# Attention over 32 pairs: three search banks in rotation, values two steps behind, pairs written out

**Profile.** One profiled execution on the slowest core, in us unless ns is written; L12 is line 12 of the kernel. 1 busy time (PEld: TensorE's weight loads), 2 busy tenths in 40 slices (PEclk: granted clock), 3 DMA queues, 4 the chain that ended last, 5 costly groups with the idle time before them and its releaser, 6 DMA issues. The chain is left out here.

```text
span 3942.9 us, 58016 instructions
## 1 busy us (share of the span) xinstructions
PE 3325.4 (84%) x20372; PEld 2112.2 (54%) x20373; DVE 2321.3 (59%) x3099; ACT 1646.4 (42%) x2032; POOL 404.1 (10%) x523
## 2 busy tenths in 40 slices
PE   6688888888888888887885999999999972599975
PEld 3333333333233333324554899999999972366644
DVE  4578887878787878845886444444444422244436
ACT  3156666666666657672231222222222220122210
POOL 0100000000000000002210111111111103300016
PEclk9679999989999989998997999999999985799987
DMA  4801111111111111002000000000000014111113
GB/s 140 225 17 25 25 25 26 25 26 25 26 25 26 25 26 25 13 3 79 0 0 22 1 0 0 0 0 0 0 0 0 0 55 177 63 45 45 45 48 115
DMA packets 77970, 140.32 MB, mean 36 GB/s; under 512 B 14176, under 2 KB 51040, under 8 KB 74336
## 3 DMA queue, kind: packets, MB, share of 16 engines
q1 hardware_dynamic: 68192, 111.79, 11.5%
q0 software_dynamic: 9600, 26.23, 2.0%
HBM read 89.47 MB, written 48.23 MB: 35 GB/s over the span
## 5 line engine op out<-in xcount | busy, mean ns | idle before, releaser
L481 ACT ACTIVATE probs<-scoresT 128x1024 f32<-128x1024 f32 x1024 | 1029.4, 1023 | 515.2 <-PE scoresT L591 514.2
L507 DVE TENSOR_REDUCE top<-search_twos 128x2 f32<-128x1024 f32 x704 | 860.8, 1223 | 195.7 <-PE search_twos L579 195.2
L591 PE MATMUL scoresT<-qst,kst 49*128 49x512 f32 x2048 | 562.3, 433 | 17.8 <-issue 15.7
L607 PE MATMUL outT<-probs,vstage 128*32 128x512 f32 x4096 | 563.7, 623 | 0.7 <-ACT probs L481 0.7
L579 PE MATMUL search_twos<-kst,qst 48*128 48x512 f32 x1408 | 392.4, 493 | 174.6 <-DVE top L507 154.7
L503 DVE TENSOR_REDUCE top<-search_ones 128x1 f32<-128x512 f32 x640 | 438.5, 685 | 116.5 <-PE search_ones L574 114.0
L579 PEld LDWEIGHTS search_twos<-kst,qst 48*128 48x128 f32 x1408 | 167.1, 193 | 490.1 <-DVE top L507 440.2
L574 PE MATMUL search_ones<-kst,qst 48*128 48x512 f32 x640 | 317.6, 496 | 66.9 <-DVE top L503 52.2
L574 PEld LDWEIGHTS search_ones<-kst,qst 48*128 48x128 f32 x640 | 123.3, 193 | 385.6 <-DVE top L503 176.7
L591 PEld LDWEIGHTS scoresT<-qst,kst 49*128 49x128 f32 x2048 | 249.7, 192 | 50.0 <-ACT probs L481 21.9
L607 PEld LDWEIGHTS outT<-probs,vstage 128*32 128x32 f32 x4096 | 81.5, 109 | 189.3 <-issue 121.9
(11 more groups left out here) (281 smaller groups left out, 5433.5 us busy)
## 6 DMA issues: line engine op xcount, KB each, us to landing
kst<-k_parts SPq DMA_DIRECT2D x192, 128.0 KB, 4.2
qst<-q_parts SPq DMA_DIRECT2D x192, 64.0 KB, 3.4
e_w<-in_L_ffn_W SPq DMA_DIRECT2D x3, 4096.0 KB, 26.5
sorted_x<-zeros SPq DMA_DIRECT2D x1, 9216.0 KB, 37.8
m_x<-sorted_x SPq DMA_DIRECT2D x72, 128.0 KB, 2.0
sorted_y<-m_y POOLq DMA_DIRECT2D x72, 128.0 KB, 2.0
q_parts<-parts SPq DMA_DIRECT2D x16, 512.0 KB, 3.2
k_parts<-parts SPq DMA_DIRECT2D x16, 512.0 KB, 4.8
```

The source lines that it names most:

```text
L481: nc.scalar.activation(probs[:, kt % RING, 2 * half:2 * half + 2], scoresT[:, half].rearrange("p (a q) -> p a q", q=512), ACT.Exp).then_in ...
L507: v.reduce_max(both, twos[:], AX.X).then_inc(two_used, 1)
L591: last = nc.tensor.matmul(scoresT[:, half, 512 * g:512 * g + 512], kst[HALF * g:HALF * g + STACK + 1, j % RING, P * kt:P * kt + P], qst[HA ...
L607: last = nc.tensor.matmul(outT[32 * q:32 * q + 32], mem.vstage[:, j % 2, kt, :], probs[:, kt % RING, 2 * (q % 2) + q // 2], start=kt == 0, ...
```

**Starting point.**

| What | Value |
|---|---|
| measured time, median of 3 | 3,945.7 us |
| the profiled execution: its time, its span | 3,944.57 us, 3,942.9 us |
| PE, DVE, ACT busy in the whole span | 84%, 59%, 42% |
| 240 to 444 us (204 us): PE, DVE, ACT busy | 177.62, 169.78, 139.28 us |
| granted TensorE clock, 200 to 1,720 us | 0.96 |
| exponential of 128 x 1,024 (L481), x1024 | 1,023 ns each |
| two key-score matmuls (L591), 1,034.23 us, on the timeline | 0.40 us |
| two search matmuls, 1,033.89 us, to the key scores after them | 0.34 us |
| value copies by GpSimd, one per pair: longest interval | 55.01 us, to 1,007.39 us |

**Task.**

```python
Q, K, V = (proj(Wq, bq), proj(Wk, bk), proj(Wv, bv))      # B, 16 heads, 2048, 16
logits = jnp.einsum('bhqd,bhkd->bhqk', Q, K) / scale * scale_matrix
attn = jax.nn.softmax(logits, axis=-1)
out = jnp.einsum('bhqk,bhkd->bhqd', attn, V) * (1.0 + yellow * eps_adaptive)
```

**Patch.** Searches become 64 single-bank matmuls and reductions per pair in a rotation of three banks, which also takes in the turn of the output; the key scores and the turn of the maxima rotate through two double banks. The values follow two key tiles behind their scores instead of one. A list, made while the kernel is built, fixes who had a bank before. All 32 pairs are written out, with no loop.

```diff
-        scoresT, outT = ps("scoresT", [P, 2, 1024]), ps("outT", [P, 512])
-        twos, ones = ps("search_twos", [P, 2, 512]), ps("search_ones", [P, 512])
+        outT = ps("outT", [P, 512])
+        ones = [ps(f"search{i}", [P, 512]) for i in range(3)]
+        scoresT = [ps(f"scoresT{i}", [P, 2, 512]) for i in range(2)]
...
-        def rounds(eng, body):
-            body(0)
-            with eng.Fori(1, ROUNDS - 1) as r:
-                body(r)
-            body(ROUNDS - 1)
...
-        TWOS = 22
-        SEARCHES = 2 * TWOS
+        SEARCHES = QB * TPB
         HALVES = 2 * TPB
-        AHEAD = 8
+        AHEAD = 6
+        LAG = 2
+        MOST_STEP = TPB - AHEAD + 1
+        OUT_STEP = 3
...
+        def bank_of(what):
+            return ones[search_place[what] % 3] if what in search_place else scoresT[keys_place[what] % 2]
+
+        def free(eng, what):
+
+            order, place, banks = ((search_order, search_place, 3) if what in search_place
+                                   else (keys_order, keys_place, 2))
+            n = place[what] - banks
+            if n >= 0:
+                kind, s, i = order[n]
+                if kind == "search":
+                    eng.wait_ge(one_used, SEARCHES * s + i + 1)
+                elif kind == "out":
+                    eng.wait_ge(o_done, s + 1)
+                elif kind == "keys":
+                    eng.wait_ge(p_ready, HALVES * s + i + 1)
+                else:
+                    eng.wait_ge(mostT_cast, s + 1)
+
+        def tile_and_quarter(i):
+
+            return i // (2 * QB) + TPB // 2 * (1 - i % 2), i // 2 % QB
...
# VectorE
-                if single:
-                    one = one_of(turn)
-                    dve.wait_ge(one_ready, ONES * s + one + 1)
-                    at = t + TPB // 2 * (one % 2)
-                    v.reduce_max(top[:, par, at, quarter:quarter + 1], ones[:], AX.X).then_inc(one_used, 1)
-                else:
-                    dve.wait_ge(two_ready, TWOS * s + turn + 1)
-                    both = top[:, par].rearrange("p (g t) c -> p g t c", g=2)[:, :, t, quarter]
-                    v.reduce_max(both, twos[:], AX.X).then_inc(two_used, 1)
+                dve.wait_ge(one_ready, SEARCHES * s + i + 1)
+                v.reduce_max(top[:, s % 2, t, quarter:quarter + 1], bank_of(("search", s, i))[:], AX.X).then_inc(one_used, 1)
...
# TensorE
+                free(pe, ("search", s, i))
+                g = t // (TPB // 2)
+                t = t % (TPB // 2)
+                nc.tensor.matmul(bank_of(("search", s, i))[:], qst[HALF * g:HALF * g + STACK, j, P * t:P * t + P],
+                                 kst[HALF * g:HALF * g + STACK, j, keys], start=True, stop=True).then_inc(one_ready, 1)
...
+            for s in range(PAIRS):
+                for step in range(TPB):
+                    of, at = searched(s, step)
+                    if s or step >= LAG:
+                        before = TPB * s + step - LAG
+                        weigh_values(before // TPB, before % TPB)
+                    if step == OUT_STEP and s:
+                        turn_out(s - 1)
+                    for c in range(QB):
+                        if of < PAIRS:
+                            search(of, QB * at + c)
+                        if c == 0:
+                            key_scores(s, step, 0)
+                        if c == 2:
+                            if step == MOST_STEP and s + 1 < PAIRS:
                                 turn_most(s + 1)
+                            key_scores(s, step, 1)
+            for kt in range(TPB - LAG, TPB):
+                weigh_values(PAIRS - 1, kt)
             turn_out(PAIRS - 1)
```

More of the change, by code:

```diff
@@ L339, in attend @@
         recip = sb("recip", [P, QB, QB])
-        scoresT, outT = ps("scoresT", [P, 2, 1024]), ps("outT", [P, 512])
-        twos, ones = ps("search_twos", [P, 2, 512]), ps("search_ones", [P, 512])
+        outT = ps("outT", [P, 512])
+        ones = [ps(f"search{i}", [P, 512]) for i in range(3)]
+        scoresT = [ps(f"scoresT{i}", [P, 2, 512]) for i in range(2)]
         loaded = [sem(f"b_loaded{j}") for j in range(RING)]
-        two_ready, two_used, one_ready, one_used = (sem(f"b_{x}") for x in ("two_ready", "two_used", "one_ready", "one_used"))
+        one_ready, one_used = sem("b_one_ready"), sem("b_one_used")
         e_ready, p_ready, pv_done = sem("b_e_ready"), sem("b_p_ready"), sem("b_pv_done")
@@ L350, in attend @@
         zeros_ready, cleared = sem("b_zeros"), sem("b_cleared")
-        ROUNDS = PAIRS // RING
         LOADS = 16 * 2 * (len(Q_PARTS) + len(K_PARTS))
-        def rounds(eng, body):
-            body(0)
-            with eng.Fori(1, ROUNDS - 1) as r:
-                body(r)
-            body(ROUNDS - 1)
-        TWOS = 22
-        SEARCHES = 2 * TWOS
-        MOST_TURN, OUT_TURN = 0, 8
-        ONES = TWOS - 2
-        one_of = lambda turn: turn - (turn > MOST_TURN) - (turn > OUT_TURN)
-        HALVES = 2 * TPB
@@ new lines, in attend, with searched @@
+        HALVES = 2 * TPB
+        AHEAD = 6
+        LAG = 2
+        MOST_STEP = TPB - AHEAD + 1
+        OUT_STEP = 3
+        def searched(s, step):
+            n = step + AHEAD
+            return s + 1 + n // TPB, n % TPB
+        search_order = [("search", 0, i) for i in range(SEARCHES)]
+        keys_order = [("most", 0, 0)]
+        search_order += [("search", 1, i) for i in range(QB * AHEAD)]
+        for s in range(PAIRS):
+            for step in range(TPB):
+                of, at = searched(s, step)
+                if step == OUT_STEP and s:
+                    search_order.append(("out", s - 1, 0))
+                if of < PAIRS:
+                    search_order += [("search", of, QB * at + c) for c in range(QB)]
+                for half in range(2):
+                    if step == MOST_STEP and half == 1 and s + 1 < PAIRS:
+                        keys_order.append(("most", s + 1, 0))
+                    keys_order.append(("keys", s, 2 * step + half))
@@ new lines, in attend @@
+        search_order.append(("out", PAIRS - 1, 0))
+        search_place = {what: n for n, what in enumerate(search_order)}
+        keys_place = {what: n for n, what in enumerate(keys_order)}
+        def bank_of(what):
[14 more added lines that the diff above has]
+                    eng.wait_ge(mostT_cast, s + 1)
@@ L393, in _, with load, shift @@
         def _(sp):
-            def load(s, j):
+            q_rows = io.q_parts.rearrange("s b f t -> s (b f) t")
+            k_rows = io.k_parts.rearrange("s b f t -> s (b f) t")
+            def load(s):
+                j = s % RING
                 for g in range(2):
                     for i, part in enumerate(Q_PARTS):
-                        rows = io.q_parts.rearrange("s b f t -> s (b f) t")
                         sp.dma_start(qst[HALF * g + DK * i:HALF * g + DK * i + DK, j, :].bitcast(F32),
-                                     rows[part, ds(DK * s, DK), SEQ // 2 * g:SEQ // 2 * g + SEQ // 2]).then_inc(loaded[j], 16)
+                                     q_rows[part, DK * s:DK * s + DK,
+                                            SEQ // 2 * g:SEQ // 2 * g + SEQ // 2]).then_inc(loaded[j], 16)
                     for i, part in enumerate(K_PARTS):
-                        rows = io.k_parts.rearrange("s b f t -> s (b f) t")
                         sp.dma_start(kst[HALF * g + DK * i:HALF * g + DK * i + DK, j, :].bitcast(F32),
-                                     rows[part, ds(DK * s, DK), :]).then_inc(loaded[j], 16)
-            def shift(s, j):
+                                     k_rows[part, DK * s:DK * s + DK, :]).then_inc(loaded[j], 16)
+            def shift(s):
                 sp.wait_ge(mostT_cast, s + 1)
                 for g in range(2):
-                    row = qst[HALF * g + STACK:HALF * g + STACK + 1, j, :].bitcast(F32)
+                    row = qst[HALF * g + STACK:HALF * g + STACK + 1, s % RING, :].bitcast(F32)
                     sp.dma_start(row.rearrange("o (t q) -> o t q", q=P),
                                  mostT[TPB // 2 * g:TPB // 2 * g + TPB // 2, :].bitcast(F32)).then_inc(shift_in, 16)
-            for j in range(RING):
-                load(j, j)
+            for s in range(RING):
+                load(s)
             sp.wait_ge(zeros_ready, 1)
@@ L418, in _ @@
                          zeros[:, :].unsqueeze(1).to_broadcast([P, MAX_TILES, D])).then_inc(cleared, 16)
[L419 to L430, removed]
+            shift(0)
+            for s in range(PAIRS):
+                if s + 1 < PAIRS:
+                    shift(s + 1)
+                if s + RING < PAIRS:
+                    sp.wait_ge(e_ready, HALVES * (s + 1))
+                    load(s + RING)
             sp.wait_ge(cleared, 16)
@@ L434, in _, with stage @@
         def _(pool):
[L435 to L439, removed]
+            def stage(s):
+                nc.gpsimd.tensor_copy(mem.vstage[:, s % 2, :, 0:VW],
```

(158 more changed lines are left out.)

**Forecast.** No engine was taken as full within an undisturbed pair; VectorE and TensorE waited on each other over search buffers. Savings of 52 (long intervals) + 136 (pairs) = 188 us from 3,945.7 gave about 3,758 us, range 3,690 to 3,850 us.

**Outcome.** New time over old: 0.9716, so faster.

The changed kernel took 3,832.75 us (median of four runs, 3,831.05 to 3,835.77) against 3,943.31 us for the kernel before: ratio 0.9716, 95% interval 0.9693 to 0.9739, 110.6 us less. The forecast was 3,758 us with a range of 3,690 to 3,850 us: the side and the range held, and 59% of the 188 us forecast came.

What follows compares the result with a forecast made beforehand.

Steps and rivals of the forecast that it cites:

- Writing out the pairs would save 52 us: Attention stage: excess of 29 x 1.8 = 52 us sits in single long intervals and goes when all pairs are written out.
- A pair would fall from 47.25 to 43 us, 136 us in all: Attention stage: three search banks in rotation, with some imperfect overlap, give 43 us per pair; 32 x 4.25 = 136 us saved.
- TensorE's 38 to 43 us: TensorE's work per pair: per key tile 1.06 us for values and 1.3 to 1.6 us for eight searches and key scores.
- Three banks hold more of VectorE's work than the block of values takes, so nothing waits: Search banks around the values: three banks hold 1.8 us of VectorE's work, more than the 1.06 us block of values.
- Values two steps behind would never wait for ScalarE: TensorE's values in the attention stage: placed two steps behind, they never wait for ScalarE; no separate saving given.
- The way to a slower kernel, reductions that don't run back to back: VectorE's 64 reductions at 0.79 us: 52 us per pair, 150 us lost against 52 gained, about 4,045 us; slower 0.07.

**Why the prediction had the side and the range, and missed 77 us of the saving.**

The main cause of the 110.6 us saved is the written-out loop, then the three search banks with the order of work around them, then a start that is through its searches sooner and reaches the full clock earlier. In the two profiled executions, 108.9 us apart, they are 51.7, 38.1 and 17.3 us, and 1.8 us lie behind. The range held by luck: without the 17.3 us at the start, which the forecast did not have, the kernel would have taken about 3,850 us, the upper end of the 3,690 to 3,850 us.

- **Writing out the pairs would save 52 us: right.** With the pairs of the old kernel written out and nothing else changed, 29 pairs took 51.7 us less in the trace and the kernel 44 us less in the measured medians (3,937.24 to 3,893.0 us, interval 30 to 60 us). The five returns to the start of the loop show in ScalarE's waits in the kernel before (timeline; the wait stands in brackets):

```profile
605.54 1.94 ACT L481 ACTIVATE probs<-scoresT 128x1024 f32<-128x1024 f32 x2 [6.15 <-PE scoresT L591]
802.36 1.94 ACT L481 ACTIVATE probs<-scoresT 128x1024 f32<-128x1024 f32 x2 [6.99 <-PE scoresT L591]
1004.51 1.94 ACT L481 ACTIVATE probs<-scoresT 128x1024 f32<-128x1024 f32 x2 [7.14 <-PE scoresT L591]
1201.18 1.94 ACT L481 ACTIVATE probs<-scoresT 128x1024 f32<-128x1024 f32 x2 [6.82 <-PE scoresT L591]
1399.94 1.94 ACT L481 ACTIVATE probs<-scoresT 128x1024 f32<-128x1024 f32 x2 [7.26 <-PE scoresT L591]
```

  They sum to 34.4 us, where such a wait is otherwise about 0.6 us: some 31 us of pause. The other 20 us or so go with the clock, which no run took apart from the pause: after a return TensorE's granted clock is at the lower level, 1.2 GHz, for up to 20 us, and then back at 2.4 GHz (windows of the kernel before, after the pause that ended near 802 us; the columns are stretch and length, busy time of TensorE, of its weight loads, of VectorE, ScalarE and GpSimd, then granted clock, DMA share and GB/s):

```profile
815.00:820.00 5.00, 5.00 (x20) 1.84 (x22) 2.52 (x3) 2.05 (x2) 0.00 (x0) 0.50 0.00 0
820.00:825.00 5.00, 4.14 (x32) 1.58 (x28) 4.42 (x5) 3.51 (x4) 0.00 (x0) 0.98 0.00 0
```

  From 510 to 1,510 us the mean clock is 0.96 with the loop, and 1.00 with the pairs written out. The Trainium skill, page "TensorE: Matmul & The Clock Gate", section "HAM oscillation — how this bites in real kernels", says that a wait between bursts of matmuls can put TensorE back to half its clock; these rows agree. The Trainium skill, page "Advanced Engine Details and Errata", section "Control Flow Timing", gives about 51 ns for a plain branch and 108 ns for a conditional one. A return to the start of this loop stopped the engines for 6 to 7 us, so the branch alone is not what it costs. What else it waits for, the profile doesn't name: TensorE's own gaps, 2.48 and 3.40 us at the return near 1,004 us, are listed as "issue". In the 20 us around each of the five returns the two DMA queues that bring instructions moved 7 to 9 packets, against 1 or 2 in most stretches of that length; that points to a wait for instructions, but no run here shows it.

- **A pair would fall from 47.25 to 43 us, 136 us in all: right side, too large.** It fell by 1.31 us, from 47.26 to 45.95 us, 42 us over 32 pairs. The forecast added up each engine's work over sixteen key tiles, or steps, and took 43 us, the top of TensorE's 38 to 43 us; the turns of the output and of the maxima stood in it with VectorE and ScalarE alone. Sixteen plain steps do come to 16 x 2.70 = 43.2 us, but that agreement is luck: TensorE's work does not set them (next point). What was left out are three longer steps of every pair: +0.74 us where the first values wait for ScalarE's copy of the last output, +1.05 us for the turn of the output, +0.87 us for the turn of the maxima, together 2.66 of the missing 2.75 us. With the turn of the output left out for all pairs but the last, the pair fell by 1.06 us. In the old kernel these turns took the place of searches in a buffer; its steps lasted 2.12 to 3.49 us, 2.95 us on the mean with the turns inside (47.26 / 16). So the forecast compared a sum without the long steps with a time that held them.

- **Three banks hold more of VectorE's work than the block of values takes, so nothing waits: wrong.** The three banks were said to hold 1.8 us of reductions against 1.06 us of values. The plain step of 2.70 us (four searches, their reductions, key scores, values) is a chain: the fourth search needs the bank of the first, waits for its reduction and starts 1.28 us after it; the values stand behind it in TensorE's order, 0.42 us later; the next first search comes 1.00 us after the values. With the first reduction of each four cut to half its columns the step fell to 2.43 us and the kernel to 3,714.5 us, with TensorE's work unchanged. With the second and third reductions cut to half, twice as much relief, the step stayed (2.71 us, 3,835.18 us), and VectorE only waited longer. With two banks in place of three the step rose to 3.31 us and the kernel to 4,150.27 us. So it is neither VectorE's rate nor TensorE's work, but the length of the bank chain around the values, that sets the step.

- **Values two steps behind would never wait for ScalarE: right in a plain step, but no gain of its own.** The old kernel's values, one tile behind but after the last key scores of a step, stood in the same place; with one step of lag the new order took 4,948.23 us. In one step per pair they do wait, 0.74 us, for ScalarE's copy of the output.

- **The start was not in the forecast.** The first finished pair came 17.3 us earlier. The searches ahead of it took 52.7 in place of 57.9 us (151.80 to 204.54 against 149.16 to 207.06 us), and from the first key scores to that copy went 48.8 in place of 63.7 us, in which the clock came up near 213 us and not near 247 us. With the old kernel written out alone that copy was still at 270.34 us, so this belongs to the rest of the change, and to more than one part of it: with two banks that copy came at 280.36 us, with three banks and the values one step behind at 284.22 us.

- **The way to a slower kernel, reductions that don't run back to back, did not occur:** four single reductions took 2.48 us, 0.62 us each.

**What to carry to other kernels.**

Sum an engine's work for the plain step, then add what happens once per round, step by step; and before a gap is called covered, follow one buffer around: who fills it, who frees it, and what stands in the filler's order between. A chain through a buffer is tested by shortening one link in it and, separately, a link beside it. A pause in a tight stage cost itself here (31 us in five) and came with a slower clock after it (some 20 us), so long intervals among even ones are worth removing first.

**What was not expected of the hardware.**

- Five returns to the start of a loop of four pairs cost 51.7 us in all, between 7 and 15 us each (the interval of the return and the next one, over 47.26 us), the pause alone 6 to 7 us; the longer the lower clock stayed, the dearer the return. A program with all 32 pairs written out showed no such interval.
- The granted clock stayed at 0.50 in the search stage of the changed kernel although TensorE's records fill it:

```profile
160.00:170.00 10.00, 10.00 (x18) 4.78 (x17) 10.00 (x18) 0.00 (x0) 0.00 (x0) 0.50 1.10 145
...
210.00:220.00 10.00, 9.82 (x58) 3.77 (x52) 7.74 (x13) 6.22 (x7) 0.00 (x0) 0.84 0.00 0
```

  It rose only after the second pass had begun at 204.54 us. With the banks of before it rose some 40 us into that pass (207.06 to about 247 us), with two banks some 19 us into it (219.24 to about 238 us). What in TensorE's work lets it rise was not settled.
- A stage with no long pause can leave the full clock too: with two banks, steps of 3.31 us ran at 1.00 from 240 to about 616 us, then the clock was at 0.50 for some 50 us, and TensorE's longest wait in the 20 us ahead of that was 0.55 us; after some 670 us at 1.00 it fell once more. Both falls came in the step that turns the output, just after TensorE had waited 0.41 us for VectorE's normalisation; the other pairs passed the same step without one, so the step alone is not the cause, which stays open. With values one step behind, which wait in every step, the mean clock from 1,000 to 2,000 us was 0.59.
